# Plain attention's lead: the experts' gates through Silu, with one product per block on GpSimd

## The chip, the cores and the metric

The kernel is one program on the 8 NeuronCores of one Trainium2 chip. Each core has TensorE (PE), VectorE (DVE), ScalarE (ACT), GpSimd (POOL) and SyncE (SP). The metric is the device time in microseconds of the slowest core; lower is better. Each core computes by itself; the cores' spans in the profiled execution lie between 1104.8 and 1110.0 us.

## The reference

Four layers follow one another: `xn = layernorm(x)`, `s = attention(xn)`, `g = silu(ffn(xn))`, `x = x + s * g`. Layers 0 and 1 have a recurrent scan and linear attention. The third layer is the one that the change touches: softmax attention with 16 heads of 8 channels over 1024 tokens, and 16 experts of 64 hidden channels of which each token takes 4.

```python
# layer 2, attention (heads h of size s = 8)
xd = (x @ W_down).reshape(b, t, h, s)
keys = einsum('bthk,hik->bthi', xd, tokeys) * s ** -0.25        # queries alike
attn = softmax(einsum('bqhs,bkhs->bhqk', queries, keys), axis=-1)
out = einsum('bhqk,bkhs->bqhs', attn, values).reshape(b, t, e) @ W_unify + b_unify
# layer 2, experts
g = einsum('th,eih->tei', x, gate_proj)
u = einsum('th,eih->tei', x, up_proj)
act = silu(g) * u
y = einsum('teh,te->th', einsum('tei,ehi->teh', act, down_proj), combine)
```

## The kernel before

Channels lie on the 128 partitions, tokens along the free axis, in two chunks of 512 (`CH`). Two experts of 64 hidden channels make one block of 128, so the third layer has 8 blocks and, with 2 chunks, 16 steps of (gate product, up product, silu(gate) * up, weight, down product).

The third layer runs as three stages with a border between them: `project_plain` (router scores, keys, queries, values, and their way through DRAM into stacks of 72 rows), `attend` with tag "2", and `finish_attention`. `attend` goes by one list, `order`, made by `attention_order`, that every engine walks in the same order. Its entries:

- "find": either a "tile" (TensorE multiplies a head's 128 queries with 512 keys into one of 3 banks of `a_ring`, L2587; VectorE takes the row maxima, L2694) or a "turn". After a head's 8 tiles VectorE reduces the halves to `mxf` (L2700); GpSimd splits that into three bf16 parts with five small operations, `split_maxima` (L2545 to L2550); at the head's turn TensorE transposes the parts through the same ring (L2578), VectorE copies the result to `mrow` (L2683), and GpSimd sends it by DMA into the stack of queries, `move_maxima` (L2558). The turn of head n stands after the fourth tile of head n+1.
- "score" (L2604, ScalarE's exponentials L2649) and "sum" (L2621): the second pass over keys, which needs the moved maxima of its four heads.
- "pair" k: the early half of block k's expert step on chunk 0, for all 8 blocks (`early=8`). TensorE makes gate and up products (`tensor_pair`, L1809, into the 3 banks that the scores use later), ScalarE reads them (`scalar_pair`), and the product of silu(gate) and up is made by VectorE for blocks 0 and 1 (`vector_pair`, FIRST_PAIRS = 2) and by GpSimd for blocks 2 to 7 (`gpsimd_pair`).

The stretch from the start of `attend` to the first score is the lead. It holds pairs 0 and 1, then 40 finds: head 0's 8 tiles; heads 1, 2 and 3 with 9 entries each (4 tiles, turn of the head before, 4 tiles); four tiles of head 4 and the turn of head 3. Pairs 2 to 7 stand after finds 4, 8, 12, 16, 20 and 24. On GpSimd the order in the middle is thus: pair 4, move of head 0, pair 5, split of head 1, pair 6, move of head 1, pair 7, split of head 2. So turn 1, which TensorE meets two entries after pair 6's matmuls, needs the split that GpSimd reaches only behind pair 5. One more entry, "rows", transposes the router's weights after find 2.

`th` and `sg` have two buffers each; ScalarE's step k waits until product k-2 is made. Matmuls in fp32 are two instructions each. ScalarE's activation functions need a table, and the compiler puts an ACT_TABLE_LOAD ahead of an activation whose function the loaded table lacks.

Of the kernel before, what the change touches and what calls it, by code (L numbers as in the profile page):

```python
# [7 lines left out]
ALU = mybir.AluOpType  # L8
ACT = mybir.ActivationFunctionType
# [36 lines left out]
class Core:  # L46
# [7 lines left out]
    def __init__(self, nc):  # L54
        self.nc = nc
        self.sbuf_tensor, self.psum_tensor, self.dram_tensor = nc.sbuf_tensor, nc.psum_tensor, nc.dram_tensor
        self.alloc_semaphore = nc.alloc_semaphore
        self.borders, self.ended, self.last, self.passed = 0, [], [], []
# [1698 lines left out]
class Experts:  # L1757
# [7 lines left out]
    def __init__(self, io, tag, sb, sem, xn, router, g, blocks, shared, repeat, tokens, early=0, more=()):  # L1765
        self.io, self.tag, self.xn, self.router, self.wide, self.g = io, tag, xn, router, router.wide, g
        self.NB, self.shared, self.repeat, self.chunks = blocks, shared, repeat, tokens // CH
        self.N = blocks * self.chunks
        self.w = sb("w", [P, blocks, 3, P])
        self.th, self.sg, self.prod, self.hid = (sb(n, [P, 2, CH]) for n in ("th", "sg", "prod", "hid"))  # L1770
        self.th_sum = sb("th_sum", [P, CH])
        self.early = early
        if early:
            self.up_sb = router.wide[:, 7, :].rearrange("p (i t) -> p i t", t=CH)
        self.products = [self.prod[:, i, :] for i in range(2)] + list(more)
        self.pairs, self.pair_mm, self.pair_read = None, sem("pair_mm"), sem("pair_read")
        self.half_ready, self.half_done, self.early_ready = sem("half_ready"), sem("half_done"), sem("early_ready")
        self.acc = None
        self.part = 4
        self.w_in = [sem(f"w_in{i}") for i in range(-(-blocks // self.part))]  # L1780
        self.down_mm, self.hid_ready = sem("down_mm"), sem("hid_ready")
        self.th_ready, self.th_sum_ready, self.g_ready = sem("th_ready"), sem("th_sum_ready"), sem("g_ready")
# [29 lines left out]
    def scalar_pair(self, act, k):  # L1812

        gate, up = self.pairs[:, 2 * k % 3, :], self.pairs[:, (2 * k + 1) % 3, :]
        act.wait_ge(self.pair_mm, 2 * k + 1)
        if k >= 2:
            act.wait_ge(self.early_ready, k - 1)
        act.activation(self.th[:, k % 2, :], gate, ACT.Sigmoid).then_inc(self.half_ready, 1)
        act.activation(self.sg[:, k % 2, :], gate, ACT.Copy).then_inc(self.pair_read, 1)
        act.wait_ge(self.pair_mm, 2 * k + 2)  # L1820
        act.activation(self.up_sb[:, k % 2, :], up, ACT.Copy).then_inc(self.pair_read, 1)

    def gpsimd_pair(self, pool, k):

        if k == FIRST_PAIRS:
            pool.wait_ge(self.early_ready, FIRST_PAIRS)
        pool.wait_ge(self.half_ready, k + 1)
        pool.wait_ge(self.pair_read, 2 * k + 2)
        pool.tensor_tensor(self.th[:, k % 2, :], self.th[:, k % 2, :], self.sg[:, k % 2, :], ALU.mult
                           ).then_inc(self.half_done, 1)  # L1830
        pool.wait_ge(self.half_done, k + 1)
        pool.tensor_tensor(self.slot(k), self.th[:, k % 2, :], self.up_sb[:, k % 2, :], ALU.mult
                           ).then_inc(self.early_ready, 1)

    def vector_pair(self, dve, k):

        dve.wait_ge(self.half_ready, k + 1)
        dve.wait_ge(self.pair_read, 2 * k + 2)
        dve.tensor_tensor(self.th[:, k % 2, :], self.th[:, k % 2, :], self.sg[:, k % 2, :], ALU.mult
                          ).then_inc(self.half_done, 1)  # L1840
        dve.wait_ge(self.half_done, k + 1)
        dve.tensor_tensor(self.slot(k), self.th[:, k % 2, :], self.up_sb[:, k % 2, :], ALU.mult
                          ).then_inc(self.early_ready, 1)

# [1263 lines left out]
```

## Time and profile before

| | |
|---|---|
| median of 3 runs | 1115.95 us (1113.73 to 1117.01) |
| the profiled execution | 1111.81 us |
| its span on core 4, the slowest | 1110.0 us |
| cores' spans, core 0 to 7 | 1105.0, 1109.2, 1108.4, 1109.0, 1110.0, 1107.8, 1105.8, 1104.8 us |
| busy, share of the span | PE 89%, DVE 62%, ACT 47%, POOL 24% |
| `attend` of the third layer, core 4 | from about 587 us to about 864 us |
| its lead, first find to first score | 594.97 us to 629.06 us |

How to read it: the first lines of the page give busy times and the clock granted to TensorE (PEclk, 1.00 is 2.4 GHz, 0.50 is 1.2 GHz). The chain of waits tells what ended last, step by step, followed back from the last instruction. The timeline lists instructions with start, duration, line, names of what they write and read, and in brackets how long their engine sat idle before them and who ended it. All rows are of core 4 unless another is named.

### The profile page before, as it was taken

The page shows a single profiled execution, that of the slowest core. Times are in us where ns is not written, and L with a number is a line of the kernel's source. Part 1 is how long each engine was busy: PE and PEld are TensorE (multiplying, and loading weights), DVE is VectorE, ACT ScalarE, POOL GpSimd, SP SyncE. Part 2 cuts the span into 40 slices and gives each one's busy share as a digit, 9 for nine tenths or more (in the row PEclk, how much of TensorE's full clock was granted, in tenths as well). Part 3 has the DMA queues.
Part 4 walks back from the last instruction along what each step waited for, and adds up shares of the span by engine and source line. Part 5 has one row for each costly group of instructions (what it writes and reads, how often), then busy time and mean ns, then how long its engine had stood idle before and what let it go on. Part 6 is the DMA issues. An engine that isn't in the chain of part 4 may idle for free.

```text
span 1110.0 us, 12175 instructions; the slowest of 8 cores (1104.8 to 1110.0 us)
## 1 busy us (share of the span) xinstructions
PE 985.6 (89%) x3814; PEld 404.1 (36%) x3814; DVE 690.8 (62%) x1206; ACT 516.2 (47%) x899; POOL 265.9 (24%) x413
## 2 busy tenths in 40 slices
PE   7878877898999999999977799999998648999994
PEld 4332222454444444444453222222222323344431
DVE  6769999684344434444456687778882456777623
ACT  4456666513335333533354365556567331344551
POOL 0037676310000000000003423232231012444421
PEclk9988999999999999999998689999999778999997
DMA  4309000004987776777244164000000257300000
GB/s 115 79 0 278 8 1 0 3 1 100 270 210 151 152 151 140 146 156 153 50 100 106 32 117 99 6 7 6 6 6 6 74 143 219 141 1 6 7 5 15
DMA packets 28929, 90.61 MB, mean 82 GB/s; under 512 B 9817, under 2 KB 12698, under 8 KB 21586
## 3 DMA queue, kind: packets, MB, share of 16 engines
q1 hardware_dynamic: 26824, 88.87, 33.9%
q10 hardware_dynamic: 504, 0.80, 0.3%
q8 instruction: 30, 0.49, 0.2%
q0 software_dynamic: 1536, 0.16, 0.1%
q14 instruction: 35, 0.29, 0.1%
HBM read 84.26 MB, written 3.82 MB: 79 GB/s over the span
## 4 chain that ended last, share of the span: by engine, by line
PE 63%; DVE 13%; issue 7%; ACT 7%; POOL 4%; DMA 3%; SPq 2%; PEld 1%; POOLq 0%; PEldq 0%; ACTq 0%; DVEq 0%
PE f_pg L1337 13%; PE f_acc L1307 13%; PE a_acc L2621 7%; PE a_ring L1859 6%; PE a_ring L2587 6%; PE a_score L2604 6%; PE a_e_acc L1875 4%; DVE ms_hs L797 3%; ACT ms_decay L741 2%; DVE a_mx L2694 2%; PE l_prod L1071 1%; ACT ms_c_sb L746 1%; ACT a_prob L2649 1%; DMA e_qst<-scratch2q 1%; SPq L2503 1%
## 5 line engine op out<-in xcount | busy, mean ns | idle before, releaser
L2649 ACT ACTIVATE a_prob<-a_score 128x512 f32<-128x512 f32 (+3 forms) x384 | 183.5, 546 | 115.1 <-PE a_score L2604 76.2
L2694 DVE TENSOR_REDUCE a_mx<-a_ring 128x1 f32<-128x512 f32 x288 | 186.4, 684 | 39.4 <-PE a_ring L2587 38.0
L1390 ACT ACTIVATE f_sg<-f_pg 128x512 f32<-128x512 f32 x162 | 95.2, 597 | 155.7 <-PE f_pg L1337 154.3
L1462 DVE TENSOR_TENSOR f_hid<-f_slot,f_sg 128x512 f32<-128x512 f32 x120 | 82.7, 692 | 122.8 <-PE f_acc L1307 110.6
L2587 PE MATMUL a_ring<-e_kst,e_qst 72*128 72x512 bf16 x352 | 133.9, 394 | 17.2 <-DMA e_qst<-scratch3q 5.1
L2604 PE MATMUL a_score<-e_qst,e_kst 75*128 75x512 bf16 (+3 forms) x384 | 133.3, 363 | 6.5 <-ACT a_prob L2649 4.9
L1337 PE MATMUL f_pg<-xn,early 128*128 128x512 f32 x216 | 111.8, 603 | 3.8 <-SPq L81 3.8
L1307 PE MATMUL f_acc<-f_hid,early 128*128 128x512 f32 x216 | 110.3, 592 | 0.0
L2060 POOL MEMSET vst<- 128x2048 f32 x2 | 3.6, 1804 | 378.7 <-PEq L81 341.1
L2621 PE MATMUL a_acc<-a_prob,vst 128*32 128x512 f32 (+3 forms) x768 | 93.8, 561 | 0.1
L2587 PEld LDWEIGHTS a_ring<-e_kst,e_qst 72*128 72x128 bf16 x352 | 34.7, 100 | 127.1 <-DVE a_mx L2694 65.3
L774 POOL TENSOR_TENSOR ms_hc<-ms_hs,ms_c_sb 128x1024 f32<-128x1024 f32 x31 | 73.0, 2358 | 31.7 <-DVE ms_hs L797 30.7
L1859 PE MATMUL a_ring<-xn_own,e_w 128*128 128x512 f32 x136 | 69.1, 632 | 2.2 <-DVE a_mx L2689 1.5
L1899 DVE SCALAR_TENSOR_TENSOR e_sg<-e_th,a_ring 128x512 f32<-128x512 f32 x42 | 28.9, 688 | 67.4 <-ACT e_th L1885 67.4
L1885 ACT ACTIVATE e_th<-a_ring 128x512 f32<-128x512 f32 x42 | 25.1, 597 | 86.1 <-PE a_ring L1859 81.1
L690 PE MATMUL ms_p_y<-ms_hc,ident 128*128 128x512 f32 x124 | 60.3, 609 | 3.0 <-POOL ms_hc L774 2.2
L1337 PEld LDWEIGHTS f_pg<-xn,early 128*128 128x128 f32 x216 | 41.2, 193 | 57.6 <-issue 56.7
L741 ACT ACTIVATE ms_decay<-delta,a_neg 128x512 f32<-128x512 f32 x64 | 43.9, 687 | 39.0 <-DVE ms_hs L797 39.0
L1307 PEld LDWEIGHTS f_acc<-f_hid,early 128*128 128x128 f32 x216 | 41.0, 190 | 51.7 <-issue 50.9
L1928 POOL TENSOR_TENSOR e_hid<-e_prod,wide 128x512 f32<-128x512 f32 x36 | 45.6, 1270 | 51.5 <-DVE e_prod L1909 51.4
L2604 PEld LDWEIGHTS a_score<-e_qst,e_kst 75*128 75x128 bf16 x384 | 37.3, 99 | 54.4 <-ACT a_prob L2649 21.5
L1875 PE MATMUL a_e_acc<-e_hid,e_w 128*128 128x512 f32 x96 | 50.5, 607 | 6.1 <-POOL e_hid L1928 6.1
(380 smaller groups left out, 1436.4 us busy)
## 6 DMA issues: line engine op xcount, KB each, us to landing
f_slot<-table SPq DMA_DIRECT2D x60, 512.0 KB, 7.1
r_slot<-table SPq DMA_DIRECT2D x20, 512.0 KB, 7.4
e_w<-in_e_w SPq DMA_DIRECT2D x10, 768.0 KB, 12.7
early<-in_e_w SPq DMA_DIRECT2D x6, 1152.0 KB, 17.4
wide<-table SPq DMA_DIRECT2D x48, 128.0 KB, 6.2
f_late<-in_e_w SPq DMA_DIRECT2D x3, 1152.0 KB, 22.6
wide<-table SPq DMA_DIRECT2D x8, 256.0 KB, 6.2
e_qst<-scratch2q SPq DMA_DIRECT2D x9, 192.0 KB
```

Of the source, the lines that this page charges most:

```text
L774: pool.tensor_tensor(hc[:, m % BUF, :], hs[:, m % BUF, :], c_sb[:, m % 2, :], ALU.mult).then_inc(hc_ready, 1)
L1307: pe.matmul(acc[:, c, :], weight(r, 1), hid[:, k % BUF, :], start=(r == 0), stop=(r == NB - 1)).then_inc(down_mm, 1)
L1337: pe.matmul(pg[:, k % GATES, :], weight(r, 0), cut(xn, c), start=True, stop=True).then_inc(gate_mm, 1)
L1390: act.activation(sg[:, k % BUF, :], pg[:, k % GATES, :], ACT.Silu).then_inc(sg_ready, 1)
L1462: dve.tensor_tensor(hid[:, k % BUF, :], experts.slot(n)[:, r % QUAD, :], sg[:, k % BUF, :], ALU.mult).then_inc(hid_ready, 1)
L1859: pe.matmul(ring.bank(entry), self.w[:, r, i, :], self.xn[:, c * CH:(c + 1) * CH], start=True, stop=True).then_inc(ring.filled, 1)
L1875: pe.matmul(self.acc[:, :], self.w[:, r, 2, :], src, start=(r == 0), stop=(r == self.NB - 1)).then_inc(self.down_mm, 1)
L2587: mm = pe.matmul(slot[:, 0:k1 - k0], qst[0:ROWS, h, q0:q0 + P], kst[0:ROWS, h, k0:k1], start=True, stop=True)
L2604: mm = pe.matmul(slot[:, 0:CH - lo], kst[:, h, g * P:(g + 1) * P], qst[:, h, qc * CH + lo:(qc + 1) * CH], start=True, stop=True)
L2621: mm = pe.matmul(acc[32 * hh:32 * hh + 32, lo:CH], vst[:, g, h0 + hh, :], prob[:, g % 2, hh, lo:CH], start=(g == 0), stop=(g == KT - 1), s ...
L2649: act.activation(prob[:, g % 2, hh, lows[g]:CH], score[:, n % NSC, 0:CH - lows[g]], ACT.Exp, scale=scale).then_inc(prob_ready, 1)
L2694: dve.tensor_reduce(mx[:, hh, qt, half:half + 1], slot[:, 0:k1 - k0], AX.X, ALU.max).then_inc(ring.emptied, 1)
```

## The change

For each pair, ScalarE no longer writes sigmoid(gate) and a copy of gate; it writes silu(gate) in one activation, and that activation now gives TensorE its gate bank back (`pair_read`). GpSimd (blocks 2 to 7) and VectorE (blocks 0 and 1) make one product, silu(gate) * up, in place of sigmoid * gate and then that times up. The semaphores between the two products are gone. All else stays, the order of entries too; the 8 later steps (chunk 1) keep their Tanh form.

```diff
@@ scalar_pair
         if k >= 2:
             act.wait_ge(self.early_ready, k - 1)
-        act.activation(self.th[:, k % 2, :], gate, ACT.Sigmoid).then_inc(self.half_ready, 1)
-        act.activation(self.sg[:, k % 2, :], gate, ACT.Copy).then_inc(self.pair_read, 1)
+        act.activation(self.th[:, k % 2, :], gate, ACT.Silu).then_inc(self.pair_read, 1)
         act.wait_ge(self.pair_mm, 2 * k + 2)
         act.activation(self.up_sb[:, k % 2, :], up, ACT.Copy).then_inc(self.pair_read, 1)
@@ gpsimd_pair
         if k == FIRST_PAIRS:
             pool.wait_ge(self.early_ready, FIRST_PAIRS)
-        pool.wait_ge(self.half_ready, k + 1)
         pool.wait_ge(self.pair_read, 2 * k + 2)
-        pool.tensor_tensor(self.th[:, k % 2, :], self.th[:, k % 2, :], self.sg[:, k % 2, :], ALU.mult
-                           ).then_inc(self.half_done, 1)
-        pool.wait_ge(self.half_done, k + 1)
         pool.tensor_tensor(self.slot(k), self.th[:, k % 2, :], self.up_sb[:, k % 2, :], ALU.mult
                            ).then_inc(self.early_ready, 1)
@@ vector_pair
-        dve.wait_ge(self.half_ready, k + 1)
         dve.wait_ge(self.pair_read, 2 * k + 2)
-        dve.tensor_tensor(self.th[:, k % 2, :], self.th[:, k % 2, :], self.sg[:, k % 2, :], ALU.mult
-                          ).then_inc(self.half_done, 1)
-        dve.wait_ge(self.half_done, k + 1)
         dve.tensor_tensor(self.slot(k), self.th[:, k % 2, :], self.up_sb[:, k % 2, :], ALU.mult
                           ).then_inc(self.early_ready, 1)
```

## Rows read from the trace of the kernel before

**Rows 1.** The page, its head: span and cores

```profile
span 1110.0 us, 12175 instructions; the slowest of 8 cores (1104.8 to 1110.0 us)
```

**Rows 2.** Chain of waits, core 4, 580 to 640 us: start, us, what

```profile
586.01 8.92 DMA e_qst<-scratch2q
...
609.63 1.28 POOL e_th L1829
```

**Rows 3.** Timeline of all engines, core 4, the lead

```profile
604.97 0.22 PE L2578 MATMUL a_ring<-identb,a_mparts 128*12 128x128 bf16 x1
...
608.64 0.16 DVE L2700 TENSOR_REDUCE a_mxf<-a_mx 128x4 f32<-128x8 f32 x1
...
612.22 0.22 POOL L2545 TENSOR_SCALAR a_neg<-a_mxf 128x4 f32<-128x4 f32 x1
...
613.79 0.27 PE L2578 MATMUL a_ring<-identb,a_mparts 128*12 128x128 bf16 x1 [2.80 <-POOL a_mparts L2550]
...
614.82 3.62 PE L1809 MATMUL a_score<-xn,e_w 128*128 128x512 f32 x4
...
623.36 0.22 PE L2578 MATMUL a_ring<-identb,a_mparts 128*12 128x128 bf16 x1 [1.93 <-POOL a_mparts L2550]
...
626.67 0.16 DVE L2700 TENSOR_REDUCE a_mxf<-a_mx 128x4 f32<-128x8 f32 x1
...
628.87 0.27 PE L2578 MATMUL a_ring<-identb,a_mparts 128*12 128x128 bf16 x1 [0.76 <-POOL a_mparts L2550]
```

**Rows 4.** Stretches of core 4: busy us (instructions) of PE, PEld, DVE, ACT, POOL; PEclk; DMA

```profile
592.80:612.00 19.20, 15.89 (x52) 6.20 (x50) 14.94 (x26) 10.51 (x20) 11.48 (x14) 1.00 0.38 85
...
613.40:620.00 6.60, 6.21 (x11) 2.12 (x11) 2.60 (x5) 2.59 (x4) 4.01 (x5) 0.50 0.00 1
...
629.00:644.00 15.00, 15.00 (x43) 3.88 (x43) 9.46 (x18) 7.17 (x12) 3.19 (x12) 0.50 0.64 109
...
644.00:659.00 15.00, 14.81 (x80) 4.00 (x77) 12.95 (x25) 9.94 (x18) 3.42 (x13) 1.00 0.53 113
```

**Rows 5.** Groups by line: busy us, mean ns of one, idle before

```profile
L1829 POOL TENSOR_TENSOR e_th<-e_th,e_sg 128x512 f32<-128x512 f32 x6 | 7.6, 1265 | 31.2 <-ACT wide L1821 31.1
...
L1819 ACT ACTIVATE e_sg<-a_score 128x512 f32<-128x512 f32 x8 | 4.7, 591 | 0.0
...
L1839 DVE TENSOR_TENSOR e_th<-e_th,e_sg 128x512 f32<-128x512 f32 x2 | 1.4, 692 | 5.8 <-ACT wide L1821 5.8
...
L1390 ACT ACTIVATE f_sg<-f_pg 128x512 f32<-128x512 f32 x90 | 53.2, 597 | 92.1 <-PE f_pg L1337 92.1
```

**Rows 6.** Timeline of ScalarE, core 4: start, us, what, idle before

```profile
273.85 0.59 ACT L1359 ACTIVATE f_fs<-f_stat 8x512 f32<-8x512 f32 x1 [0.36 <-PE f_stat L1316]
...
568.34 1.28 ACT L1638 ACT_TABLE_LOAD   x1 [1.12 <-PEq L81]
...
587.28 1.31 ACTq L2025 DMA_DIRECT2D e_qst<-scratch2q  x3
...
589.54 0.60 ACT L1818 ACTIVATE e_th<-a_score 128x512 f32<-128x512 f32 x1 [7.95 <-PE a_score L1809]
...
606.84 0.60 ACT L1818 ACTIVATE e_th<-a_score 128x512 f32<-128x512 f32 x1 [1.05 <-PE a_score L1809]
```

**Rows 7.** Timeline of TensorE, core 3: first find, turns 0 and 3

```profile
591.64 0.60 PE L2587 MATMUL a_ring<-e_kst,e_qst 72*128 72x512 bf16 x2 [0.65 <-DMA e_qst<-scratch2q]
...
603.15 0.22 PE L2578 MATMUL a_ring<-identb,a_mparts 128*12 128x128 bf16 x1
...
625.54 0.27 PE L2578 MATMUL a_ring<-identb,a_mparts 128*12 128x128 bf16 x1 [0.76 <-POOL a_mparts L2550]
```

**Rows 8.** A stretch of core 3, columns as in rows 4

```profile
626.00:647.00 21.00, 21.00 (x61) 5.18 (x60) 12.02 (x22) 9.57 (x16) 3.80 (x13) 0.50 0.74 155
```

**Rows 9.** Stretches of core 4 in the last layer's attention, columns as in rows 4

```profile
924.00:927.20 3.20, 1.97 (x7) 0.62 (x6) 2.65 (x7) 0.39 (x1) 0.28 (x2) 1.00 0.97 261
...
927.40:930.60 3.20, 3.20 (x5) 1.35 (x4) 0.97 (x2) 0.60 (x1) 0.48 (x1) 0.50 0.63 158
```

More of the change, by code:

```diff
@@ L1776, in __init__ @@
         self.pairs, self.pair_mm, self.pair_read = None, sem("pair_mm"), sem("pair_read")
-        self.half_ready, self.half_done, self.early_ready = sem("half_ready"), sem("half_done"), sem("early_ready")
+        self.early_ready = sem("early_ready")
         self.acc = None
```

## The prediction

> **What bounds the kernel now.** I read the page first (the span is 1110.0 us on core 4 [rows 1]), then the chain of waits through the stretch that the change touches, then the timeline of every engine there, and last the granted clock by stretches. The lead of the third layer's `attend` begins when the first head's queries have landed: the chain stands on that DMA from 586.01 to 594.93 us [rows 2]. From there it would follow TensorE and VectorE, which find row maxima, but in the middle it runs through GpSimd's pair products [rows 2]. The reader is to see why in the timeline [rows 3]: VectorE has head 1's maxima ready 0.16 us after 608.64, GpSimd is busy with pair 5's two products and takes them up only at 612.22, and turn 1 comes to TensorE at 613.79 after 2.80 us of idling on exactly this. The same happens with turn 2 at 623.36, behind pair 7 (1.93 us), and hardly with turn 3 (0.76 us), which has no pair ahead of it. The second thing to see is TensorE's clock: 1.00 up to 612 us, 0.50 right after the idle time at turn 1, and 0.50 again from 629 to 644 us, deep into the loop of scores [rows 4]. So pair 7's four matmuls took 3.62 us at half clock [rows 3]. GpSimd sets the end of the lead; TensorE and VectorE set the rest of the stage.
>
> **Removed.** GpSimd loses six products of 1.27 us, 7.6 us of its 594 to 629 us [rows 5]. VectorE loses two of 0.69 us, ScalarE eight copies of 0.59 us [rows 5], which are not on the path by themselves: ScalarE waits for TensorE ahead of each gate [rows 6].
>
> **Added.** The Silu costs what the Sigmoid did: 0.597 us for this shape elsewhere in the kernel [rows 5] against 0.60 [rows 6]. A Silu needs a table that the router's Sigmoid did not leave, so I take one more table load, 1.28 us [rows 6]. ScalarE's three DMA issues at 587.28 take 1.31 us [rows 6], then the load ends at 589.87, and the first Sigmoid began at 589.54 [rows 6]: the first Silu is 0.33 us late and ends at 590.47, before the copy ended that it replaces (590.1 + 0.5). Nothing is lost. What hides it is the DMA of queries that lasts until 594.93 [rows 2]; if the load came behind the wait for the gate instead, Silu 0 would end 1.28 us later, still 3.5 us ahead of that landing. Without this cover it would cost 0.3 to 1.3 us. The table that serves Silu also serves Copy: at 273.85 a Copy stands between Silus with no load ahead of it [rows 6]. The load for the exponentials stays single and moves with the last copy, far from its first use. No wait is added; the gate's bank is given back by the Silu, about 0.5 us earlier than now, and TensorE's next matmul into it is issued later than either.
>
> **Moved, step by step on core 4.** *Start.* VectorE's first maximum stands behind pair 1's second product; one product less frees it 0.69 us earlier, but the first tile is there only at about 595.4. Between 0 and 0.4 us can come of it; I take 0.2. *Turn 1.* Pair 5's gate is read at 606.84 [rows 6]. The up matmul is two instructions of 0.43 us behind it, so its copy runs from about 607.7 to 608.3, and one product of 1.27 us follows after 0.1: GpSimd is free at 609.7, or 609.5 with the start's 0.2. Its split takes from 612.22 to the turn at 613.79, 1.57 us [rows 3], so turn 1 comes at 611.1 and not at 613.79: 2.7 us earlier. GpSimd still holds it by about 0.5 us, since the maxima alone would allow 608.44 + 2.2 = 610.6 (2.20 us from the start of L2700 to the turn where nothing is in the way, 626.67 to 628.87 [rows 3]). *Turn 2.* Two tiles (0.6 us), then pair 7: 3.62 us now, half of that, 1.8, at full clock, as TensorE no longer stands still for 2.8 us before it; it ends at 613.5. Two more tiles with their maxima end with L2700 at about 615.2. Behind pair 7's single product GpSimd is free at 615.6; the split makes turn 2 possible at 617.2, the maxima alone at 615.2 + 2.2 = 617.4. From here VectorE is late last. Turn 2 moves from 623.36 to 617.4: 5.9 us. *Turn 3.* From turn 2 to turn 3 there is no pair, and the time is 623.36 to 628.87 = 5.5 us now [rows 3], at either clock VectorE's pace; so turn 3 comes at 622.9, 5.9 us earlier, and the first score with it. The split at GpSimd and the turn's own round trip stay.
>
> **The other cores.** The slowest core counts. Core 3 loses about 1.5 us more than core 4 before its turn 0 (603.15 - 591.64 = 11.5 us from its first find [rows 7], core 4 604.97 - 594.97 = 10.0 [rows 3], its first find being in the table above), and that is not GpSimd's. From turn 0 to turn 3 core 4 will need 622.9 - 604.8 = 18.1 us; core 3 needs 625.54 - 603.15 = 22.4 now [rows 7]. It gains 4.3 us. With its 1109.0 us before it comes to 1104.7, core 4 to 1110.0 - 5.9 = 1104.1. The slowest goes from 1110.0 to 1104.7, 5.3 us.
>
> **The clock behind the lead.** From 644 us, at full clock, TensorE did 80 instructions in 15 us; before, at half clock, 43 in the same time and the same mix [rows 4]. One microsecond of half clock in the loop of scores therefore costs 1 - 43/80 = 0.46 us. Core 4 pays 15 us of it from the first score on, 6.9 us; core 3 pays 21 us [rows 8]. I take it that this stays. After pair 7 the new lead has 9 us of finds alone, paced by VectorE: eight tiles and a turn in 5.5 us, TensorE busy with them some 0.3 to 0.4 us each (two back to back take 0.60 [rows 7]), 2.4 to 3.2 of 5.5 us, or 44 to 58%. In the last layer TensorE was 1.97 of 3.20 us busy, 62%, and its idle pieces came to 1.23 us in all; right behind this the clock was at 0.50 [rows 9]. So it should be lost once in the new lead too, and come back as late after the first score as now. *TensorE: Matmul & The Clock Gate* in the Trainium skill (section on why this matters for kernels) advises against long idle gaps between bursts, so that the clock isn't dropped; by that rule, with the long gaps at turns 1 and 2 gone, the clock would stay up and the sum would be that of the first rival. The last layer's rows speak against it.
>
> **The sum.** The profiled execution took 1111.81 us with a span of 1110.0. Minus 5.3 it is 1106.5 us. The median of the runs shown, 1115.95, lies 4.1 us above the profiled one; the same 5.3 us from it gives 1110.6 us. The unknowns here are the start (0 to 0.4), how soon GpSimd gets pair 5's product (up to 0.6 at turn 1), and the clock's return, which moves by several us from core to core: between 3.0 and 7.5 us saved, 1108.5 to 1113.
>
> **Rivals.** *The clock stays up.* Then the half-clock stretch of the score loop goes as well: 5.3 + 15 x 0.46 = 12.2 us saved, 1103.7. For it speaks that in the first drop the clock fell behind a 2.8 us gap; against it, the drop in the last layer [rows 9]. *The clock comes back late on the slowest core.* The lead's tail now may fall to half clock, and the return after the first score may be nearer to core 3's 21 us than to core 4's 15: 6 us more cost 2.8, and 2.5 us saved are left, 1113.4. Cores differ already that much, so it needs no new cause. *Slower:* the same place, the loop of scores. If the half clock lasted 11.5 us or more longer than now, 11.5 x 0.46 = 5.3 us would eat the gain, and beyond that point the kernel is slower; at 20 us longer, 9.2 - 5.3 = 3.9 us slower, 1119.9. For it: in the loop at half clock TensorE is already busy without a break (15.00 of 15.00 us [rows 4]) and its clock still stayed at 0.50 for all of it. Against it: the work of that loop is unchanged, and no core here takes over 21 us.
>
> **How the numbers follow.** Forecast 0.70, clock stays up 0.12, late return 0.13, slower 0.05. The likeliest gives 1110.6. The range goes from the first rival to beyond the second, 1103.5 to 1114.5; the slower case is left out with the tails. A measurement of this kernel tells about 0.3%, 3.35 us, from no change. Of the forecast's 3.0 to 7.5 us nearly nine tenths lie above that (0.61), all of the first rival (0.12), and about a third of the second (0.04): faster 0.77, same 0.19, slower 0.04.
>
> **What would show it.** Right: L1818's Silus eight times 0.60 us and one new table load near 588.6; a single GpSimd product per pair; turn 1 with at most 0.5 us of waiting for GpSimd; pair 7's matmuls in 1.8 to 2 us; first find to first score in 28 us and not 34; the clock at 0.50 from about 618 to some 15 us behind the first score. Wrong: table loads between Silu and Copy; a wait for the stacks' DMA in place of GpSimd's at heads 1 to 3; a clock of 1.00 through the lead's end, which gives the first rival; or a half-clock stretch in the score loop far from 15 us.

## The result and the profile after

The changed kernel took 1111.46 us in the median, the kernel before 1115.3 in the same comparison (22 runs each). The ratio is 0.996, 95% interval 0.9944 to 0.9977: 4.5 us less, between 2.6 and 6.2. The prediction was 1110.6. Ratios, and the means of cores further down, leave out runs in which one die was disturbed.

The page's head, where the kernel before has [rows 1]:

```profile
span 1107.5 us, 12164 instructions; the slowest of 8 cores (1100.3 to 1107.5 us)
```

The table of cores, three of its eight rows:

```profile
core 4: 1101.6 us, clock 0.949
core 5: 1107.5 us, clock 0.954
core 6: 1106.8 us, clock 0.948
```

Core 4, the slowest before, is 8.4 us faster. The slowest is now core 5, and only 2.5 us faster than core 4 was. The mean of the eight spans went from 1107.5 to 1102.7.

The timeline of core 4 through the lead answers to [rows 3]: start, duration, engine, line, tiles, and in brackets the idle time before it with who ended it. The turn is now L2569, the last reduction L2691, the split's first step L2536.

```profile
599.54 0.81 PE L2578 MATMUL a_ring<-e_kst,e_qst 72*128 72x512 bf16 x3 [0.64 <-DMA e_kst<-scratch2k]
...
602.74 0.22 PE L2569 MATMUL a_ring<-identb,a_mparts 128*12 128x128 bf16 x1
...
606.16 1.26 POOL L1827 TENSOR_TENSOR pw_trig<-e_th,wide 128x512 f32<-128x512 f32 x1 [0.66 <-ACT wide L1820]
606.41 0.16 DVE L2691 TENSOR_REDUCE a_mxf<-a_mx 128x4 f32<-128x8 f32 x1
...
607.40 0.22 POOL L2536 TENSOR_SCALAR a_neg<-a_mxf 128x4 f32<-128x4 f32 x1
...
608.97 0.22 PE L2569 MATMUL a_ring<-identb,a_mparts 128*12 128x128 bf16 x1 [0.20 <-POOL a_mparts L2541]
...
609.77 1.88 PE L1809 MATMUL a_score<-xn,e_w 128*128 128x512 f32 x4
...
615.17 0.27 PE L2569 MATMUL a_ring<-identb,a_mparts 128*12 128x128 bf16 x1 [0.73 <-POOL a_mparts L2541]
...
618.53 0.16 DVE L2691 TENSOR_REDUCE a_mxf<-a_mx 128x4 f32<-128x8 f32 x1
...
620.44 0.26 PE L2569 MATMUL a_ring<-identb,a_mparts 128*12 128x128 bf16 x1 [0.47 <-POOL a_mparts L2541]
```

Head 1's maxima are ready at 606.57 (606.41 + 0.16) and the split begins at 607.40, held 0.8 us by pair 5's one product; before, it was 3.4 us (608.80 to 612.22 in [rows 3]). TensorE waits 0.20 us at turn 1 instead of 2.80, and 0.73 at turn 2 instead of 1.93. Pair 7 takes 1.88 us and not 3.62. The first row shows another wait that stands ahead of turn 0: head 1's keys.

Stretches of the same core, columns as in [rows 4] (busy us and instructions of PE, PEld, DVE, ACT, POOL, then the granted clock):

```profile
609.00:614.70 5.70, 4.43 (x13) 1.47 (x13) 4.58 (x10) 2.66 (x4) 3.79 (x7) 1.00 0.00 1
614.70:620.60 5.90, 4.76 (x10) 1.01 (x10) 5.75 (x12) 0.00 (x0) 1.84 (x8) 0.50 0.00 1
620.60:635.60 15.00, 15.00 (x44) 3.86 (x44) 9.69 (x18) 7.16 (x12) 3.19 (x12) 0.50 0.62 142
635.60:642.00 6.40, 6.40 (x23) 1.40 (x20) 2.96 (x6) 2.39 (x4) 0.61 (x1) 0.50 0.59 187
642.00:657.00 15.00, 14.93 (x83) 3.95 (x81) 13.69 (x26) 10.52 (x20) 3.79 (x15) 1.00 0.08 21
```

The clock is full through turn 1 and pair 7, falls to 0.50 at 614.7, and comes back at 642.0, 21.4 us behind the first score at 620.63. On the eight cores this took 10.7 to 21.4 us, 15.3 in the mean; before, it was 10.5 to 21.4, mean 15.0.

The groups by line on this core, as in [rows 5]:

```profile
L1818 ACT ACTIVATE e_th<-a_score 128x512 f32<-128x512 f32 x8 | 4.8, 597 | 11.1 <-PE a_score L1809 11.0
...
L1833 DVE TENSOR_TENSOR e_prod<-e_th,wide 128x512 f32<-128x512 f32 x2 | 1.4, 692 | 6.4 <-ACT wide L1820 6.4
L1818 ACT ACT_TABLE_LOAD x1 | 1.3, 1283 | 7.2 <-issue 7.2
```

And ScalarE's timeline at the start, as in [rows 6]:

```profile
585.04 1.31 ACTq L2016 DMA_DIRECT2D e_qst<-scratch2q  x3
586.38 1.28 ACT L1818 ACT_TABLE_LOAD   x1 [7.17 <-issue]
587.68 0.60 ACT L1818 ACTIVATE e_th<-a_score 128x512 f32<-128x512 f32 x1
```

There is one table load, of 1.28 us, and the first Silu begins 1.30 us after the load's start, 0.02 us behind its end. *ScalarE: Activation LUTs* in the Trainium skill (section "What ACT_TABLE_LOAD costs") gives about 1283 ns for a load and about 1380 ns more of draining for a switch. This row confirms the first and shows nothing of the second. ScalarE idled ahead of this load; at 877.35 on the same core a load stands 0.01 us behind one activation and 0.02 us ahead of the next, so no draining shows there either.

Core 5 shows what now makes a core the slowest. Its timeline at the first find, and its stretch behind it:

```profile
598.74 1.03 PE L2578 MATMUL a_ring<-e_kst,e_qst 72*128 72x512 bf16 x2 [4.02 <-DMA e_qst<-scratch2q]
```

```profile
596.90:603.70 6.80, 4.96 (x14) 2.54 (x15) 2.58 (x4) 1.17 (x2) 0.00 (x0) 0.50 0.57 124
```

Its queries landed 4 us late, and then the first finds ran at half clock: 12.2 us to turn 0, where core 4 has 11.2.

Four spacings carry the comparison, each the mean over eight cores, from the starts in the TensorE timeline: first find (L2578), turns 0 to 3 (L2569), first score (L2595). The lead is first find to first score. The last column is the mean span of the cores over the timed runs, with its standard error; for the kernel before these are the 34 runs beside e1 to e4.

| kernel | first find to turn 0 | turn 0 to 1 | turn 1 to 2 | turn 2 to 3 | lead | mean span |
|---|---|---|---|---|---|---|
| before | 10.97 | 8.67 | 8.65 | 5.49 | 33.97 | 1108.9 ± 0.2 |
| changed | 10.92 | 6.22 | 6.21 | 5.10 | 28.65 | 1102.6 ± 0.3 |

The experiments ran in three groups, each on another chip and each with the kernel before beside it: e1 to e4 (kernel before 1108.9 ± 0.2), e5 to e8 (1108.9 ± 0.3), and e9, e10, b1 and b2 (1109.7 ± 0.4). Between groups a difference in mean span of under 1 us says little; the ratios given are against the kernel before of the same group.

### The profile page after: what moved, and what is told of

It reads as the page before. It is cut to its first block, busy times and chain, and to the rows that moved or that the text cites. A ratio compares the mean times of both kernels' runs of the same rounds, so it can differ in the third digit from the quotient of the medians.

```text
span 1107.5 us, 12164 instructions; the slowest of 8 cores (1100.3 to 1107.5 us)
## 1 busy us (share of the span) xinstructions
PE 982.4 (89%) x3814; PEld 403.1 (36%) x3814; DVE 689.0 (62%) x1204; ACT 514.5 (46%) x892; POOL 258.3 (23%) x407
## 4 chain that ended last, share of the span: by engine, by line
PE 60%; DVE 14%; issue 7%; DMA 7%; ACT 6%; POOL 2%; SPq 2%; PEld 1%; POOLq 0%; PEldq 0%; ACTq 0%; DVEq 0%
PE f_acc L1307 11%; PE f_pg L1337 11%; PE a_acc L2612 7%; PE a_ring L2578 6%; PE a_ring L1850 6%; PE a_score L2595 5%; PE a_e_acc L1866 4%; DVE ms_hs L797 3%; DVE a_mx L2685 2%; DMA r_slot<-table 2%; ACT ms_decay L741 2%; PE l_prod L1071 1%; ACT ms_c_sb L746 1%; DMA f_slot<-table 1%; DMA e_qst<-scratch2q 1%
## 5 line engine op out<-in xcount | busy, mean ns | idle before, releaser
L2578 PE MATMUL a_ring<-e_kst,e_qst 72*128 72x512 bf16 x352 | 134.0, 395 | 20.1 <-DMA e_qst<-scratch3q 5.8
L2595 PE MATMUL a_score<-e_qst,e_kst 75*128 75x512 bf16 (+3 forms) x384 | 133.6, 363 | 6.5 <-ACT a_prob L2640 4.9
L2578 PEld LDWEIGHTS a_ring<-e_kst,e_qst 72*128 72x128 bf16 x352 | 34.8, 100 | 128.9 <-DVE a_mx L2685 64.9
L774 POOL TENSOR_TENSOR ms_hc<-ms_hs,ms_c_sb 128x1024 f32<-128x1024 f32 x31 | 73.0, 2356 | 31.8 <-DVE ms_hs L797 31.8
L1890 DVE SCALAR_TENSOR_TENSOR e_sg<-e_th,a_ring 128x512 f32<-128x512 f32 x42 | 28.9, 687 | 66.7 <-ACT e_th L1876 66.7
L2595 PEld LDWEIGHTS a_score<-e_qst,e_kst 75*128 75x128 bf16 x384 | 37.4, 99 | 53.9 <-ACT a_prob L2640 20.5
## 6 DMA issues: line engine op xcount, KB each, us to landing
e_w<-in_e_w SPq DMA_DIRECT2D x10, 768.0 KB, 10.8
f_late<-in_e_w SPq DMA_DIRECT2D x3, 1152.0 KB, 23.2
```

The source lines that it names most:

```text
L774: pool.tensor_tensor(hc[:, m % BUF, :], hs[:, m % BUF, :], c_sb[:, m % 2, :], ALU.mult).then_inc(hc_ready, 1)
L2578: mm = pe.matmul(slot[:, 0:k1 - k0], qst[0:ROWS, h, q0:q0 + P], kst[0:ROWS, h, k0:k1], start=True, stop=True)
L2595: mm = pe.matmul(slot[:, 0:CH - lo], kst[:, h, g * P:(g + 1) * P], qst[:, h, qc * CH + lo:(qc + 1) * CH], start=True, stop=True)
```

## The experiments

**e1, the changed kernel again.** No edit.

> The changed kernel once more, as the measure for the others on the same chip. Theory: 3 to 5 us under the kernel before; first find to first score 28 to 29.5 us on every core, against 34 before. Rival (the first comparison was chance): within 2 us of the kernel before.

Median 1111.33 us, ratio 0.9956 (0.9928 to 0.9983). Lead 27.7 to 29.2 us (one core was under the 28 expected), mean 28.5; mean span 1102.8 ± 0.4. The first comparison was not chance.

**e2, GpSimd's product twice.**

```diff
         pool.wait_ge(self.pair_read, 2 * k + 2)
+        pool.tensor_tensor(self.sg[:, k % 2, :], self.th[:, k % 2, :], self.up_sb[:, k % 2, :], ALU.mult)
         pool.tensor_tensor(self.slot(k), self.th[:, k % 2, :], self.up_sb[:, k % 2, :], ALU.mult
```

> GpSimd makes each of its six products twice (the extra one goes into the unused sg), ScalarE and VectorE stay as changed. Theory (GpSimd's queue held turns 1 and 2 back): turn 0 to turn 1 goes from 6.2 us to about 8.5, turn 1 to turn 2 from 6.2 to 7.5 or more, the lead from 28.6 to 33 or 34 us, TensorE idles 2 to 3 us at turn 1 for GpSimd, and the time is back at the kernel before, within 2 us. Rival (the gain came from ScalarE giving the gate bank back earlier, or from VectorE's product less): the lead stays at 28 to 30 us and the time at the changed kernel's.

The timeline of core 4 (the turn is L2570 here):

```profile
611.89 1.26 POOL L1827 TENSOR_TENSOR e_sg<-e_th,wide 128x512 f32<-128x512 f32 x1
...
612.09 0.22 PE L2570 MATMUL a_ring<-identb,a_mparts 128*12 128x128 bf16 x1 [2.17 <-POOL a_mparts L2542]
...
620.26 0.26 PE L2570 MATMUL a_ring<-identb,a_mparts 128*12 128x128 bf16 x1 [1.74 <-POOL a_mparts L2542]
```

TensorE idles at turns 1 and 2 on GpSimd again. Turn 0 to 1 took 8.1 us, 1 to 2 7.8, the lead 32.3, mean span 1106.5 ± 0.2, ratio 0.9992 (0.9962 to 1.0023). Of the 5.3 us that the lead gained, this one product per pair takes 3.7 back, less than was expected (a lead of 33 or 34 us). The main cause is GpSimd's queue; 1.6 us were still open, and e8 is for them.

**e3, GpSimd's product cut to 16 columns.**

```diff
-        act.activation(self.up_sb[:, k % 2, :], up, ACT.Copy).then_inc(self.pair_read, 1)
+        act.activation(self.slot(k) if k >= FIRST_PAIRS else self.up_sb[:, k % 2, :], up, ACT.Copy
+                       ).then_inc(self.pair_read, 1)
@@
-        pool.tensor_tensor(self.slot(k), self.th[:, k % 2, :], self.up_sb[:, k % 2, :], ALU.mult
+        pool.tensor_tensor(self.slot(k)[:, 0:16], self.th[:, k % 2, 0:16], self.slot(k)[:, 0:16], ALU.mult
```

> GpSimd multiplies only 16 of 512 columns per block (the other columns of blocks 2 to 7 keep up alone, so that part of the experts' product is left out); ScalarE copies up straight into the slot. Theory (VectorE's pace sets the lead now, GpSimd's remaining product is covered): turn 0 to turn 1 and turn 1 to turn 2 stay at 6.0 to 6.2 us, the lead within 0.7 us of the changed kernel, the time within 2 us of it. Rival (each product still stands on the path with its 1.2 us): the lead 2.5 us or more shorter, the time 2.5 us or more less.

The timeline of core 4, turns 1 and 2:

```profile
609.14 0.22 PE L2570 MATMUL a_ring<-identb,a_mparts 128*12 128x128 bf16 x1
...
615.59 0.22 PE L2570 MATMUL a_ring<-identb,a_mparts 128*12 128x128 bf16 x1 [0.69 <-POOL a_mparts L2542]
```

Turn 1 waits for nobody, but turn 2 still waits 0.69 us for a split that no product holds up. Turn 0 to 1 took 5.95 us (0.27 less than 6.22), turn 1 to 2 6.44 (0.23 more): what turn 1 wins, turn 2 gives back. Turn 0 to turn 3 is 17.5 us in both. Lead 28.9, mean span 1102.9 ± 0.8 against e1's 1102.8, ratio 0.9932 (0.9905 to 0.996). One run 8 us above the others widens that error; the other nine have 1102.1. In the lead GpSimd's remaining product is worth nothing more, and in the mean span at most 0.7 us.

**e7, ScalarE's copy kept.**

```diff
-        act.activation(self.th[:, k % 2, :], gate, ACT.Silu).then_inc(self.pair_read, 1)
+        act.activation(self.th[:, k % 2, :], gate, ACT.Silu)
+        act.activation(self.sg[:, k % 2, :], gate, ACT.Copy).then_inc(self.pair_read, 1)
```

> The changed kernel with ScalarE's copy of the gate kept, and the bank given back by that copy as before; nobody uses the copy. Theory (ScalarE's part costs little): the copy of up comes 0.3 to 0.5 us later, GpSimd's product with it; turn 0 to turn 1 up to 0.4 us more than 6.2, the lead 28.5 to 29.3 us, the time within 1 us of the changed kernel. Rival (the bank given back earlier carries a part of the gain): the lead 30 us or more.

Turn 0 to 3 took 17.65 us in the mean, 0.1 more than the changed kernel's 17.5 to 17.6. The lead is 29.4, just above what was expected, and the difference lies ahead of turn 0 (11.55 us), where one core of the eight had its queries late and took 13.0; e8, with the same copy, took 10.8 there, so this is not put down to the copy. Mean span 1103.6 ± 0.7, ratio 0.9971 (0.9944 to 0.9999). Alone, ScalarE's part is worth 0.1 us between the turns.

**e8, GpSimd and ScalarE as before.** e7's copy, and two dependent products with the wait between them.

```diff
+        pool.tensor_tensor(self.th[:, k % 2, :], self.th[:, k % 2, :], self.sg[:, k % 2, :], ALU.mult
+                           ).then_inc(self.half_done, 1)
+        pool.wait_ge(self.half_done, k - FIRST_PAIRS + 1)
         pool.tensor_tensor(self.slot(k), self.th[:, k % 2, :], self.up_sb[:, k % 2, :], ALU.mult
```

> ScalarE's gate copy and GpSimd's two products with the wait between them, all as before; only Silu stands for Sigmoid (so blocks 2 to 7 hold silu(gate) times gate times up, not what is asked) and VectorE makes one product for blocks 0 and 1. Theory (what e2 left of the lead, 32.3 against 34.0 us, is ScalarE's copy and the wait between the products): lead 33.5 to 34.3 us. Rival (the rest was VectorE's second product at the start): lead as in e2, 32.3 us.

The timeline of core 4:

```profile
602.95 1.27 POOL L1828 TENSOR_TENSOR e_th<-e_th,e_sg 128x512 f32<-128x512 f32 x1
...
604.29 1.27 POOL L1831 TENSOR_TENSOR pw_trig<-e_th,wide 128x512 f32<-128x512 f32 x1
...
613.02 0.22 PE L2573 MATMUL a_ring<-identb,a_mparts 128*12 128x128 bf16 x1 [2.77 <-POOL a_mparts L2545]
```

Turn 1 waits 2.77 us, as in [rows 3]. Turn 0 to 1 8.60 us, turn 1 to 2 8.56, lead 33.5 (expected 33.5 to 34.3), mean span 1108.9 in its one run that counts, as the kernel before. So 1.2 of the open 1.6 us are the later copy and the wait between the products, which delay GpSimd where its queue is full: with one product, in e7, the copy cost 0.1. The two were not told apart. The rest, against 33.97 and 33.5 us in the two traces of the kernel before, is within the spread of the cores, save for 0.3 us at turn 3 that is told further down.

**e9, VectorE's product twice.** The edit of e2, in `vector_pair`.

> The changed kernel with VectorE making its product twice for blocks 0 and 1. Theory (VectorE's part is worth 0 to 0.4 us, and nothing where the first tile or head 1's keys come later): first find to turn 0 within 0.4 us of the changed kernel's 10.8, the lead within 0.7 us of 28.6, the rest as there. Rival (the start is VectorE's): turn 0 0.7 us or more later on every core.

First find to turn 0 11.1 us, against 10.9 and 10.7; lead 28.9; 1110.04 us in the one run. VectorE's part is worth at most 0.2 to 0.4 us, which is no more than the spread of this spacing.

**b1, the kernel before again.** No edit.

> The kernel before once more, for a second trace of it. Theory (the start of the lead is as in the changed kernel and its first finds are late only by chance): the first find comes 6.5 to 7.2 us after the first pair matmul in the mean of the cores, as in the changed kernels, and not the 6.2 of the first trace; lead 33.5 to 34.3 us. Rival (Silu's table load delays the start): 6.2 us again.

Lead 33.5 us, 1117.95 us in the one run. The first find came 6.67 us after the first pair matmul, 6.57 in b2 below, 6.17 in the first trace: 6.5 us over 24 cores. The changed kernel has 6.9, e1 7.2. In both forms it moves from core to core by more than that (5.3 to 8.4 and 5.9 to 10.1). The three highest values of the two changed traces, 8.1, 10.0 and 10.1, are those of late queries. Silu's table load can't hold back the first head's queries at their issue: on all eight cores of all eleven traces with Silu it starts only after ScalarE's last issue of them has ended (586.38 against 585.04 + 1.31 = 586.35 on core 4 above). A delay by some other way is not settled; the first find comes 6.2 to 7.4 us after the first pair matmul in the traces with Silu and nothing ahead of the find, 6.2 to 6.7 in those without.

**e4, extra matmuls in the second half of the lead.**

```diff
                     if e[0] == "find":
                         find(e[1])
+                        if side.early and 24 <= e[1] < 40:
+                            if e[1] == 24:
+                                router.wait_rows(pe)
+                            keep_clock(pe, acc, io["sb_ident"], 1)
```

`keep_clock` issues so many matmuls of 128x128 into `acc`; `wait_rows` waits once until the router's rows, which pass through that bank, are read.

> The changed kernel with one extra 128x128 matmul on TensorE behind each of the 16 last finds of the lead, into a bank that nobody reads then. Theory (the clock is lost in the finds behind pair 7 because TensorE stands still between them, and each us of half clock in the loop of scores costs 0.42 to 0.46 us): the granted clock stays 1.00 past the first score, first score to the first output matmul falls from 240 to 245 us to about 235.5 us, and the time is 5 to 7 us under the changed kernel, with the lead up to 1 us longer at most. Rival (the clock falls in that place whatever TensorE does): the clock is 0.50 from about 618 us as in the changed kernel, and the time is the same or up to 1 us more.

Stretches of core 1 around its first score at 624.02, and its timeline at the fourth score (L2595):

```profile
616.00:624.00 8.00, 6.65 (x40) 5.04 (x39) 7.77 (x16) 0.66 (x1) 3.26 (x12) 1.00 0.00 0
624.00:628.70 4.70, 3.89 (x17) 1.22 (x15) 4.34 (x10) 3.20 (x7) 1.39 (x5) 1.00 0.26 67
628.70:638.90 10.20, 9.82 (x31) 2.35 (x32) 5.39 (x10) 3.80 (x7) 1.79 (x7) 0.50 0.75 164
```

```profile
626.39 0.39 PE L2595 MATMUL a_score<-e_qst,e_kst 75*128 75x512 bf16 x1 [0.59 <-DMA e_qst<-a_mrow]
```

The clock stayed at 1.00 through the end of the lead on all eight cores, so the theory holds there and its rival falls. But on six of them it fell in the loop after all, 2.6 to 5.1 us behind the first score, for 7 to 10 us. First score to first output matmul, called the stage from here on, took 240.35 us in the mean, not 235.5; the one core that kept the clock to the end needed 237.21. Mean span 1101.7 ± 0.4, ratio 0.993 (0.9899 to 0.9961): 1 us for the mean core, not 5 to 7.

**e5, extra matmuls in the two waits of the loop's start too.** On top of e4:

```diff
+                    if side.early and what == "turn" and n == GH:
+                        keep_clock(pe, acc, io["sb_ident"], 2)
                     ring.wait_free(pe, entry)
@@
                     if g == 0:
+                        if side.early and n == GH - 1:
+                            keep_clock(pe, acc, io["sb_ident"], 3)
```

> As e4_fill, with three extra matmuls ahead of the fourth score (where TensorE waits 0.6 us for the moved maxima) and two ahead of the turn of head 4 (0.5 us of waiting). Theory (the clock fell 4 to 5 us into the loop of scores in e4 for those thin places): no stretch at 0.50 in the first 30 us of the loop on any core, first score to the first output matmul 237.2 us as on the one undisturbed core of e4, the time 2 to 5 us under the changed kernel's and 1 to 4 under e4's. Rival (the loop at full clock cannot hold it whatever fills it): the half clock comes there again, 10 us long, and the time is e4's.

Stretches of core 6 (first score at 625.23), at the loop's start and near its end:

```profile
625.20:630.00 4.80, 4.64 (x27) 2.51 (x25) 4.44 (x10) 3.30 (x7) 1.46 (x6) 1.00 0.29 72
630.00:640.00 10.00, 9.62 (x54) 2.81 (x52) 7.99 (x16) 6.18 (x12) 2.35 (x8) 1.00 0.75 157
...
831.30:838.20 6.90, 6.90 (x23) 1.34 (x23) 0.00 (x0) 3.23 (x6) 0.05 (x1) 0.51 0.07 14
```

No core was at half clock in the first 30 us of the loop. TensorE was busy for 4.64 of 4.80 us where in e4 it was for 3.89 of 4.70. The 32nd further score came 26.6 us after the first on all eight cores, and the stage took 237.2 us on two of them, as expected. On the other six it took 238.3 to 240.0: there a stretch of 3.4 or 6.8 us at half clock appeared 206 to 208 us into the loop. So part of the gain is given back late. Such a stretch stands 206 to 213 us behind the first score on 23 of the 32 cores of the four traces whose clock was held at the loop's start (e5, e6, e10, b2), on one of eight in e4, and on 4 of the 72 cores of the nine traces without extra matmuls. Mean span 1099.6 ± 0.5, 3.0 us under the changed kernel's; ratio 0.9925 (0.9892 to 0.9958).

This prices the clock. With 10.7, 15.5 and 21.4 us of half clock behind the first score (cores of the changed kernel's trace) the same 32 scores took 29.6, 31.8 and 34.2 us, where they take 26.6 at full clock: 3.1, 5.2 and 7.6 us for it, 0.29, 0.34 and 0.36 us per us.

**b2, the kernel before with e5's extra matmuls.**

> The kernel before with the extra matmuls of e5_fill_scores. Theory (GpSimd's hold on turns 1 and 2 and the clock behind the lead are separate terms): lead 33.5 to 34.5 us, no stretch at 0.50 in the loop's first 30 us, first score to the first output matmul 237.2 to 239 us, the time 3 us under the kernel before, as e5's mean core is 3 us under the changed kernel's. Rival (TensorE's wait at turn 2 lets the clock fall before the extra matmuls can hold it): the half clock runs into the loop and the time is the kernel before's.

Stretches of core 4, whose first score came at 632.54:

```profile
616.20:623.00 6.80, 6.10 (x13) 3.11 (x14) 2.33 (x5) 2.49 (x4) 4.08 (x6) 0.50 0.00 0
623.00:632.50 9.50, 7.09 (x44) 5.53 (x42) 8.42 (x17) 0.48 (x1) 4.41 (x13) 1.00 0.01 1
632.50:642.50 10.00, 9.68 (x55) 3.92 (x55) 8.20 (x17) 6.52 (x12) 2.35 (x8) 1.00 0.52 109
```

On this core the clock is lost at turn 1, where TensorE still waits (2.78 us), on three others only behind turn 2, but it is back before the loop on every core. Lead 34.6 us, stage 238.3 in the mean, ratio 0.9971 (0.9943 to 0.9999). The mean span is 1105.6 ± 0.3, 3.3 us under the kernel before of the table and 4.2 under the one of its own group; from the changed kernel to e5 it was 3.0. Within such a difference the two gains add: the change is worth 6.0 us with the extra matmuls (b2 to e5) and 6.3 without. Lead and stage together say the same inside the traces, 5.0 us and 5.2.

**e6 and e10, extra matmuls ahead of the first find too.** On top of e5, with N = 12 and N = 6:

```diff
+                    if side.early and i == 0:
+                        keep_clock(pe, acc, io["sb_ident"], N)
                     if tile == tiles[0] and qc == 0:
                         stacks.wait(pe, h)
```

> As e5_fill_scores, with twelve extra matmuls (2.6 us at full clock) ahead of the first find, where cores whose queries land late idle up to 5 us and then pay 7 us of half clock in the first finds. Theory (the slowest core is the one with the late queries, so the time follows its first find and that half-clock stretch): early cores start up to 2.6 us later, late cores lose their stretch at 0.50 behind the first find (first find to turn 0 of 10.5 to 11 instead of 12 to 13 us), the time 0 to 2 us under e5's. Rival (the late start alone counts): within 1 us of e5, or up to 2.6 us more, by the cores that had no wait.

> As e6_fill_start with six extra matmuls ahead of the first find in place of twelve (1.3 us at full clock). Theory (early cores pay at most 1.3 us and the late one keeps its clock): first find to turn 0 under 11 us on every core, no stretch at 0.50 behind the first find, the mean of the cores' spans 1 us over e5's 1099.6, the slowest core as in e5 or 1 us less; time 5 to 8 us under the kernel before. Rival (six are too few to hold the clock over 4 to 5 us of waiting): a late core still has 7 us at 0.50 behind its first find, and the time is up to 1 us over e5's.

With twelve, the timeline of core 5 reads:

```profile
590.58 2.84 PE L159 MATMUL a_acc<-ident 128*128 128x128 f32 x24
593.25 0.60 PE L2582 MATMUL a_ring<-e_kst,e_qst 72*128 72x512 bf16 x2
```

The first find came 1.0 us later than in e5 in the mean (8.07 us after the first pair matmul, against 7.11), but first find to turn 0 took 9.78 us on every core, against 10.87: what starts late finds head 1's keys landed. No half clock stood behind a first find. The mean span is 1101.7 ± 0.3, 2.1 us over e5's; of that these spacings and a stage 0.8 us longer give 0.7, and the rest is open. Ratio 0.9929 (0.9892 to 0.9967). The time came out where the rival had put it, but not by its reason: the later start is made good by turn 0 (first pair matmul to first score 36.1 us, in e5 36.2).

With six, the first find was no later (7.09), the spacing to turn 0 10.0, the mean span 1099.5 ± 0.6, ratio 0.9914 (0.988 to 0.9949): the lowest of all, and not told from e5 by these runs. No half clock followed a first find, but no core in that trace had its queries very late (7.7 us at most), so the rescue of a late core was not shown. Core 5 lost the clock in the loop in spite of the extra matmuls; behind those ahead of its fourth score (L2601) TensorE still waited 1.35 us for the moved maxima:

```profile
630.46 0.39 PE L2601 MATMUL a_score<-e_qst,e_kst 75*128 75x512 bf16 x1 [1.35 <-DMA e_qst<-a_mrow]
```

```profile
626.60:631.90 5.30, 3.95 (x22) 1.95 (x22) 3.81 (x9) 2.59 (x6) 1.59 (x6) 1.00 0.15 19
631.90:642.10 10.20, 10.20 (x34) 2.96 (x34) 5.44 (x10) 4.15 (x8) 1.60 (x6) 0.50 0.73 127
```

## Why the prediction was right, and where it was not

**The mechanism** held. GpSimd's queue set turns 1 and 2 (e2, e8), and VectorE's pace with the pairs' matmuls on TensorE takes over where its product is gone (e3). Turn 0 to 1 was predicted at 6.3 us (604.8 to 611.1) and took 6.22; turn 1 to 2 at 6.3 and took 6.21. ScalarE's and VectorE's parts were called off the path, and e7 and e9 show them off it. But the 5.3 us are not the price of the product alone: with a full queue each later handing-over on GpSimd's way counts too, 1.2 us of the lead between e2 and e8.

**Turn 2 to turn 3** is the step that failed: the time of 5.5 us was put down as "at either clock VectorE's pace". It took 5.10 us in the mean, so the term was mis-sized by 0.4 us, for two reasons. One is the clock: the spacing is 5.05 or 5.06 us on five cores, whose clock fell 0.8 us or more behind turn 2, and 5.14 to 5.26 on the three where it fell earlier; in the kernel before it is 5.29 on the two cores whose clock fell 0.9 us or more behind turn 2, and 5.51 to 5.57 on the other six. The other is larger and was GpSimd's, not VectorE's. Ahead of turn 3 GpSimd stood idle for 0.43 us between the first two operations of its split, where it otherwise does for 0.14; in the changed kernel it is 0.14 here too, too little to be printed:

```profile
627.65 0.19 POOL L2546 CAST a_mparts<-a_neg 128x4 bf16<-128x4 f32 x1 [0.43 <-POOL a_neg L2545]
```

```profile
618.88 0.21 POOL L2536 TENSOR_SCALAR a_neg<-a_mxf 128x4 f32<-128x4 f32 x1 [2.06 <-DVE a_mxf L2691]
619.22 0.19 POOL L2537 CAST a_mparts<-a_neg 128x4 bf16<-128x4 f32 x1
```

From the split's start to turn 3 it is 1.85 us or more on all 24 cores of the three traces with Sigmoid and 1.56 or 1.57 on all 88 with Silu, e8 among them, which has the old two products on GpSimd. At turn 3 TensorE waits 0.76 us before and 0.47 after. So 0.3 of the 0.4 us are this pause. What made it is open; the number of products did not. The prediction's 2.20 us from the last reduction to the turn, "where nothing is in the way", was read at turn 3 and held the pause too: in the changed kernel it is 1.91 (618.53 to 620.44).

**The start** was to bring 0.2 us. First find to turn 0 took 10.92 us in the mean against 10.97, so that nothing can be shown. Head 1's keys were in the prediction only as a sign of being wrong: core 4 waited 0.64 us for them, and three others 0.55 to 1.06 us, ahead of turn 0 and not in place of GpSimd's wait (in the trace before, three cores had such a wait). Core 4 met it with its first find at 591.50 and not at 594.97, and took 11.25 us to turn 0 where it had taken 9.99. So its lead was 29.1 us and not 28, although turn 0 to first score took 17.9 and not 18.3. An early start is swallowed by the keys' landing, as e6 shows from the other side.

**The slowest core.** Core 3's turn 0 to turn 3 was to shrink by 4.3 us, from 22.4; it took 17.5 and shrank by 4.9. But the slowest cores were 5 and 6, for reasons that the prediction didn't have: core 5's first find came 4.3 us later than the mean core's, and core 6's 2.3 us later, with 2.5 us more than the mean behind the stage. The forecast of 5.3 us is what the lead lost in the mean of the cores (33.97 to 28.65), and it lies between the 6.3 us of the mean core and the 4.5 (2.6 to 6.2) of the time. The sum came near because the lead's gain is the same on all cores, not because the right core was named; in that the forecast had luck. Of the mean core's 6.3 us, 5.3 are the lead's. Another 0.8 to 0.9 lie behind the stage, where the change touches nothing and the prediction had nothing: from the first output matmul to the end the three traces with Sigmoid took 238.2, 237.9 and 238.2 us in the mean, and the eleven with Silu 236.8 to 237.4. e8 is among these (237.2) with the old copies and the old number of products on GpSimd, and e9 (237.2) with VectorE's two. So it is not the number of instructions taken away; how it comes about no run settles.

**The clock** fell in the new lead, as predicted, and at the place predicted: 23.2 us behind the first find on core 4 (614.7 - 591.50; predicted 618 - 594.97 = 23.0), 23.1 to 26.3 on the eight. Core 5 alone lost it twice, the first time while it waited for its queries. Its return behind the first score kept its mean (15.3 us for 15.0). The rule that the prediction quoted from *TensorE: Matmul & The Clock Gate* in the Trainium skill (section "Why this matters for your kernels") would have kept it at 1.00, as no idle time of more than 0.73 us was left at a turn; the stretch from 614.7 on speaks against that. e4 shows what keeps it there: work between the finds. 

**The price of 0.46 us** per us of half clock was too high. It was read from instruction counts on a stretch where TensorE had work without a break; the loop's start has waits that cover some of it, so the first 10.7 us cost 3.1, and 15.5 us cost 5.2, not 7.1. The forecast did not use it, but the rival of a clock that stays up did: worth 12.2 us there, and in fact 5.3 + 5.2 = 10.5 at most, of which e5's mean core got 3.0 beyond the change: its lead is 0.4 us longer (29.1), and the late stretch leaves the mean stage at 238.8 and not 237.2. The point from which half clock would have made the kernel slower lay at about 13 us (5.3 by the 0.41 between 15.5 and 21.4 us) instead of 11.5. The mean of no trace came near it, but one core did: core 1 of e7 stayed at half clock for 27.0 us behind its first score, 12 more than the mean, and was the slowest of its run by 7.4 us (1114.5).

## What to carry to other kernels

Read who ends the wait on the engine that matters, and ask how full that engine's queue is: a second product of 1.27 us per step cost 3.7 us of the lead, as it put GpSimd's queue behind, and removing nearly all of the other one gained nothing. A gain that is the same on all cores carries through to the slowest, but when a transfer makes one core late it is another core that counts; compare the mean span as well, which here had a standard error of 0.2 to 0.8 us where the slowest core's had 0.6 to 1.7. Price a clock on the stretch in which it is lost, from cores with different lengths of it, and not by the ratio of instructions at both levels.

## What was not expected of the hardware

The length of the stage follows the clock nearly alone: with no stretch at 0.50 in the loop, first score to first output matmul took 237.17 to 237.24 us on seven cores of three kernels (e4, e5, b2); only in e10 did two such cores take longer, 237.6 and 237.8. In the loop of scores TensorE's clock fell 5 us behind the first score when it had been busy for 3.89 of 4.70 us there (e4), and stayed at half for 10.2 us while it was busy for 9.82 of them. And where the clock was held at the loop's start, a half-clock stretch mostly followed 206 us or more later, on 23 cores of 32 against 4 of 72 without extra matmuls; why was not tried. The third is that Silu in place of Sigmoid, whatever the number of products, came with 0.3 us less of a pause inside GpSimd's last split and with 0.8 to 0.9 us less behind the stage, where no instruction was changed.
